# Attention in two stretches of values products a head pair, with eight places for probabilities

## The diff under test

The values are multiplied in two stretches of eight units a pair, behind the scores of units 1 and 9, and the last eight of the last pair behind its scores. Layer 0 has 8 places for probabilities: the two more lie in a weight slot at first and in a bias set from the middle of pair 4 on; layer 1 keeps 6. The shift stands behind two units of its stretch, and the sums ahead of its last unit. Each unit of scores has one maximum among its passes, and the three missing ones are made in pair 1. Work on ScalarE, VectorE and the DMA queue is placed anew around this, and the last two weight chunks of layer 0 are rounded on ScalarE behind unit 15 of the last pair.

```diff
--- before.py
+++ after.py
@@ -62,13 +62,12 @@
 UNITS = (2 * QT, KEY_T)
 ADDS = (2 * QT - 2, KEY_T - 1)
 PARTS = (2, 1)
-GROUPED = 4
 LATE = 3
 WARM_UP, MID, REWARM = 15, 1, 3
 
 
 ORDER = (list(range(QT)), [1, 2, 3, 0, 4])
-P_SLOTS = 6
+P_SLOTS = (8, 6)
 LAST = PAIRS - 1
 EARLY = 4
 
@@ -127,9 +126,9 @@
 
 
 
-BEFORE = [1] * 9 + [0, 0] + [1] * 5
+BEFORE = [1] * 2 * QT
 BEFORE_FIRST = [1] * 8 + [0, 0, 0] + [1] * 5
-BEHIND = [u in (1, 5) for u in range(2 * QT)]
+BEHIND_SECOND = [2 * (u == 1) + (u == 5) for u in range(2 * QT)]
 IN_V = 8
 SHIFT_AT = 9
 
@@ -140,7 +139,7 @@
     for q in range(p + 1):
         before = BEFORE if q else BEFORE_FIRST
         for e in range(u + 1 if q == p else 2 * QT):
-            n += before[e] + (BEHIND[e] if q else 0)
+            n += before[e] + (BEHIND_SECOND[e] if q == 1 else 0)
     return min(n, LAST * 2 * QT)
 
 
@@ -203,6 +202,12 @@
 
 THREE_FROM = units_before(0, LAST - 1) + 10
 EVERY_UNIT = [(f, p, u) for f in range(LAYERS) for p in range(PAIRS) for u in range(UNITS[f])]
+
+
+def prob_ring(ug):
+
+    first = units_before(1, 0)
+    return (ug - first) % P_SLOTS[1] if ug >= first else ug % P_SLOTS[0]
 
 
 def slot_at_unit(f, ug):
@@ -329,7 +334,7 @@
     in_b = m.put("in_b", [128, CT, TOKENS], F32R)
     x_norm = m.put("x_norm", [128, CT, TOKENS], at=one)
     xin = m.put("xin", [128, CT, TOKENS], at=one + 24 * KB)
-    prob = m.put("prob", [128, P_SLOTS, 2, HALF], at=one)
+    prob = m.put("prob", [128, P_SLOTS[1], 2, HALF], at=one)
 
 
     acc = m.put("acc", [128, 2, HALF], at=one + 24 * KB)
@@ -380,6 +385,7 @@
     raw.append(m.put("raw4", [128, CT, CHUNK], at=m.at + 6 * KB))
     w_lo.append(m.put("w_lo4", [128, CT, CHUNK], F32R, at=m.at + 6 * KB))
     m.at += 20 * KB
+    prob_more = [m.put(f"prob_more{n}", [128, 2, 2, HALF], at=at) for n, at in enumerate((slot_at[0], bias_at[0]))]
     b_hi, b_lo, b_hi_raw, b_lo_raw = [], [], [], []
     for s, at in enumerate(bias_at):
         b_hi.append(m.put(f"b_hi{s}", [128, TOKENS], F32R, at=at))
@@ -510,7 +516,11 @@
         return score[:, (n // 2 + f) % 2, n % 2, 0:CHUNK]
 
     def prob_at(ug, keys=128, queries=HALF):
-        return prob[0:keys, ug % P_SLOTS, :, 0:queries]
+
+        n = prob_ring(ug)
+        if n < P_SLOTS[1]:
+            return prob[0:keys, n, :, 0:queries]
+        return prob_more[int(ug >= units_before(0, LAST - 1) + QT)][0:keys, n - P_SLOTS[1], :, 0:queries]
 
     def in_halves(f):
 
@@ -543,11 +553,7 @@
             return 1
         if p == LAST:
             return 0 if h else 2
-        if p == LAST - 1 and h:
-            return 2
-        if h or p == 0:
-            return (2 * ((maxima_until(p + 1, 1) if h else maxima_until(p, 10)) - IN_V) + 2) % 3
-        return 2
+        return 2 if h or p else (2 * (maxima_until(0, 10) - IN_V) + 2) % 3
 
     def acc_at(f, p, h=0):
 
@@ -748,26 +754,27 @@
             for p in range(PAIRS):
                 if p:
                     broadcast(p - 1, 0)
-                pack(p, 1)
+                pack(p, 1, range(1))
                 if p:
                     gather(p - 1, 1)
+                pack(p, 1, range(1, 3))
+                if p:
+                    store(p - 1, 1)
+                    broadcast(p - 1, 1)
                 if p + 3 < PAIRS:
                     load_bias(p + 3)
-                if p:
-                    store(p - 1, 1)
-                if p == LAST - 1:
-
-                    sp.wait_ge(shift_mm, LAST + 1)
-                    weights(0, 9)
-                if p:
-                    broadcast(p - 1, 1)
                 if p == LAST:
                     sp.wait_ge(score_ok, unit_no(0, LAST, QT - 1))
                     weights(0, 10)
-                gather(p, 0)
                 if p < LAST:
                     pack(p + 1, 0, range(1))
+                gather(p, 0)
                 if p == LAST - 1:
+
+                    sp.wait_ge(shift_mm, LAST + 1)
+                    sp.wait_ge(pv_done, unit_no(0, LAST - 1, QT - 1))
+                    sp.wait_ge(added, add_no(0, LAST - 1, QT - 1))
+                    weights(0, 9)
                     all_packed(LAST - 1)
                     weights(0, 11)
                 store(p, 0)
@@ -822,7 +829,7 @@
                     for u in range(UNITS[f]):
                         ug = units_before(f, p) + u
                         t, a, b = unit_at(f, u)
-                        now = prob[:, ug % P_SLOTS, :, 0:b - a]
+                        now = prob_at(ug, 128, b - a)
                         before = adds_before(f, p)
                         if f == 0:
                             h, t = u // QT, u % QT
@@ -837,7 +844,7 @@
                             if t > 1:
                                 gp.wait_ge(added, before + h * half_adds(p) + t - 1)
 
-                            with_ = prob[:, (ug - 1) % P_SLOTS, :, :] if t == 1 else into
+                            with_ = prob_at(ug - 1) if t == 1 else into
                             nc.gpsimd.tensor_tensor(into, with_, now, ALU.add).then_inc(added, 1)
                             continue
                         if u == 0:
@@ -969,10 +976,12 @@
                 t, a, b = unit_at(f, u)
                 keys = keys_of(f, t)[1]
                 act.wait_ge(score_ok, ug + 1)
-                if ug >= P_SLOTS:
-                    act.wait_ge(pv_done, ug + 1 - P_SLOTS)
-                    act.wait_ge(added, add_no(*EVERY_UNIT[ug - P_SLOTS]))
-                    g, q, e = EVERY_UNIT[ug - P_SLOTS]
+                if ug >= P_SLOTS[f]:
+                    first = units_before(1, 0)
+                    ahead = first - 1 if first <= ug < first + P_SLOTS[1] else ug - P_SLOTS[f]
+                    g, q, e = EVERY_UNIT[ahead]
+                    act.wait_ge(pv_done, ahead + 1)
+                    act.wait_ge(added, add_no(g, q, e))
                     if g == 0 and q == LAST and e % QT > half_adds(LAST):
                         act.wait_ge(sum_mm, part_no(0, LAST, e // QT))
                 nc.scalar.activation(prob_at(ug, keys, b - a), score_at(slot_at_unit(f, ug))[0:keys, :, 0:b - a],
@@ -1031,28 +1040,40 @@
             for p in range(PAIRS):
                 ahead = p + 2 < PAIRS
                 for u in range(UNITS[0]):
+                    if u == 0 and p and ahead:
+                        bias_turn(p + 2, 0)
+                    if u == 8:
+                        if p < LAST:
+                            widen(p + 1)
+                        if p == 0:
+                            bias_turn(2, 0)
                     exponential(0, p, u)
-                    if ahead and u in ((1, 5) if p else (5, 9)):
-                        bias_turn(p + 2, int(u == (5 if p else 9)))
-                    if ahead and u == 9:
+                    if u == 1 and p and ahead:
+                        bias_turn(p + 2, 1)
                         bias_first(0, p + 2)
+                    if u == 1 and 0 < p < LAST:
+                        sums_copy(0, p - 1, 1)
                     if u == 1 and p:
                         out_copy(0, p - 1, 1)
-                    if p and u == (2 if p == LAST else 1):
-                        sums_copy(0, p - 1, 1)
+                    if u == 1 and p == LAST:
+                        weight_hi(0, QK_CHUNKS + V_CHUNKS)
                     if u == 3 and p:
                         out_hi(0, p - 1, 0)
-                    if u in (1, 13, 15) and p == LAST:
-                        weight_hi(0, QK_CHUNKS + V_CHUNKS + (1, 13, 15).index(u))
-                    if u == 8 and p < LAST:
-                        widen(p + 1)
-                    if u == 9 and 0 < p < LAST:
-                        sums_copy(0, p, 0)
+                    if u == 4 and p == LAST:
+                        sums_copy(0, p - 1, 1)
+                    if u == 15 and p == LAST:
+                        weight_hi(0, QK_CHUNKS + V_CHUNKS + 1)
+                        weight_hi(0, QK_CHUNKS + V_CHUNKS + 2)
                     if u == SHIFT_AT and p < LAST:
                         bias_hi(p + 1)
+                        if p == 0:
+                            bias_turn(2, 1)
+                            bias_first(0, 2)
+                        else:
+                            sums_copy(0, p, 0)
                     if u == 10 and p in (0, LAST):
                         sums_copy(0, p, 0)
-                    if u == 11:
+                    if u == (11 if p == LAST else 13):
                         out_copy(0, p, 0)
                     if u == 14 and 0 < p < LAST:
                         out_hi(0, p - 1, 1)
@@ -1204,6 +1225,8 @@
 
                 p, k = n // (2 * QT) + 1, n % (2 * QT)
                 t, part, _, _ = max_at(0, k)
+                if k == 0:
+                    dve.wait_ge(col_ok, p)
                 for h in range(2):
                     dve.wait_ge(half_mm, 2 * (n - IN_V) + h + 1)
                     nc.vector.reduce_max(max_part[:, t, part, h:h + 1], lot[:, (2 * (n - IN_V) + h) % 3, :], AX.X)\
```

(30 more changed lines are left out.)

## The computation

```python
def _L0_conv_ref(x, Wq, bq, Wk, bk, Wv, bv, Wp, bp, rel_h, rel_w):   # full attention
    q, k, v = heads(x @ Wq + bq), heads(x @ Wk + bk), heads(x @ Wv + bv)
    attn = jnp.einsum('bqd,bkd->bqk', q, k) / np.sqrt(HD)
    attn = (attn.reshape(b * NH, h, w, h, w)
            + rel_bias_h[:, :, :, :, None] + rel_bias_w[:, :, :, None, :]).reshape(b * NH, hw, hw)
    attn = jax.nn.softmax(attn, axis=-1)
    out = jnp.einsum('bqk,bkd->bqd', attn, v)
    ...
    return out @ Wp + bp

x = x + _L0_conv_ref(_gn(x), ...)
x = x + _L1_conv_ref(_gn(x), qkv_w, out_w)      # softmax over a 7 x 7 neighbourhood
```

## The kernel as it stood

| | before |
|---|---|
| time, median of 3 runs | 655.88 us (655.46 to 657.38) |
| profiled execution: time, span of the slowest core | 656.8 us, 655.0 us |
| spans of the 8 cores | 652.6 to 655.0 us |
| TensorE (PE) busy | 644.4 us, 98%, 4144 matmuls |
| VectorE (DVE), ScalarE (ACT), GpSimd (POOL) busy | 353.5, 275.4, 228.0 us |
| L1706, values products (both layers) | 504 matmuls |
| L1642, score products | 476 + 238 + 178 matmuls of the three largest groups |
| L978, exponentials | 119, mean 911 ns |
| L841, additions of probabilities | 38 of 2494 ns, 7 of 2642 ns, 30 of 2443 ns |
| L1209, maxima, 128x512 | 144 of 686 ns |
| L867, rounding of a weight chunk on ScalarE | 24 of 1482 ns |

### Its profile

The page is one execution under the profiler, slowest core; times in us unless marked ns, Lnnn a source line. Parts: engine busy times, 40 slices in busy tenths (PEclk is TensorE's granted clock), DMA queues, the critical chain, the costliest instruction groups (busy, mean ns, idle before and its releaser), DMA issues.

```text
span 655.0 us, 10306 instructions; the slowest of 8 cores (652.6 to 655.0 us)
## 1 busy us (share of the span) xinstructions
PE 644.4 (98%) x4144; PEld 463.8 (71%) x4144; DVE 353.5 (54%) x461; ACT 275.4 (42%) x323; POOL 228.0 (35%) x112
## 2 busy tenths in 40 slices
PE   9999999999999999999999998999999999999998
PEld 3777778888986555655556555558888989996676
DVE  5845433264555575766657633472677346516852
ACT  0533335233215856666565366440025212245530
POOL 0000000000005979787897879670020000006520
PEclk9999999999999999999999998999999999999999
DMA  8214545111035453462514436335502011121112
GB/s 252 90 48 177 130 153 135 48 50 49 1 65 87 67 102 70 73 107 42 104 35 80 67 89 152 84 100 146 208 0 97 24 74 50 49 66 48 35 49 96
DMA packets 51022, 55.68 MB, mean 85 GB/s; under 512 B 33824, under 2 KB 35872, under 8 KB 50976
## 3 DMA queue, kind: packets, MB, share of 16 engines
q1 hardware_dynamic: 50784, 54.91, 33.3%
q10 hardware_dynamic: 192, 0.13, 0.1%
HBM read 32.89 MB, written 7.91 MB: 62 GB/s over the span
## 4 chain that ended last, share of the span: by engine, by line
PE 85%; POOL 10%; ACT 2%; DVE 1%; issue 1%; POOLq 0%; ACTq 0%
PE score L1494 15%; PE score L1495 14%; PE score L1496 14%; PE lot L1706 11%; PE score L1642 11%; PE lot L1567 7%; POOL acc L841 7%; PE score L1736 3%; POOL acc_second L841 2%; PE lot L1726 2%; PE lot L1531 1%; PE lot L1494 1%; PE lot L1496 1%; PE lot L1495 1%; PE lot L1612 1%; ACT prob L978 1%
## 5 line engine op out<-in xcount | busy, mean ns | idle before, releaser
L978 ACT ACTIVATE prob<-score 128x1024 f32<-128x1024 f32 (+4 forms) x119 | 107.3, 911 | 79.2 <-PE score L1642 77.9
L1209 DVE TENSOR_REDUCE max_part<-lot 128x1 f32<-128x512 f32 x144 | 93.6, 686 | 45.2 <-PE lot L1567 41.2
L1706 PE MATMUL lot<-prob,v 128*64 128x512 f32 (+4 forms) x504 | 105.1, 548 | 0.0
L1642 PE MATMUL score<-q_hi,k_both 64*128 64x512 f32 (+4 forms) x476 | 102.7, 382 | 0.8 <-ACT prob L978 0.8
L841 POOL TENSOR_TENSOR acc<-acc,prob 128x1024 f32<-128x1024 f32 x38 | 94.8, 2494 | 13.8 <-ACT prob L978 8.9
L841 POOL TENSOR_TENSOR acc<-prob 128x1024 f32<-128x1024 f32 x7 | 18.5, 2642 | 188.5 <-ACT prob L978 183.9
L841 POOL TENSOR_TENSOR acc_second<-acc_second,prob 128x1024 f32<-128x1024 f32 x30 | 73.3, 2443 | 18.5 <-ACT prob L978 14.6
L1567 PE MATMUL lot<-k_both,q_hi 64*128 64x512 f32 (+2 forms) x240 | 75.9, 404 | 0.6 <-issue 0.3
L1642 PEld LDWEIGHTS score<-q_hi,k_both 64*128 64x128 f32 (+1 forms) x476 | 61.3, 184 | 20.4 <-issue 9.9
L1642 PE MATMUL score<-q_lo,k_both 64*128 64x512 f32 (+4 forms) x238 | 68.4, 364 | 0.0
L1706 PEld LDWEIGHTS lot<-prob,v 128*64 128x64 f32 (+1 forms) x504 | 31.6, 136 | 51.1 <-issue 39.0
(11 more groups left out here) (152 smaller groups left out, 1337.2 us busy)
## 6 DMA issues: line engine op xcount, KB each, us to landing
raw<-weights SPq DMA_DIRECT2D x24, 768.0 KB, 4.6
g_mem<-g SPq DMA_DIRECT2D x6, 1024.0 KB, 4.5
packed<-b_hi SPq DMA_DIRECT2D x96, 64.0 KB, 2.4
packed<-b_lo SPq DMA_DIRECT2D x96, 64.0 KB, 2.3
kept<-r_mem SPq DMA_DIRECT2D x24, 128.0 KB, 3.0
xr<-x_t SPq DMA_DIRECT2D x6, 512.0 KB, 6.8
xin<-x_t SPq DMA_DIRECT2D x5, 512.0 KB, 7.8
b_lo_raw<-g_mem SPq DMA_DIRECT2D x12, 128.0 KB, 3.7
```

What stands on the lines that cost most here:

```text
L978: nc.scalar.activation(prob_at(ug, keys, b - a), score_at(slot_at_unit(f, ug))[0:keys, :, 0:b - a], ACT.Exp, scale=SCALE).then_inc(prob_ok, 1)
L1209: nc.vector.reduce_max(max_part[:, t, part, h:h + 1], lot[:, (2 * (n - IN_V) + h) % 3, :], AX.X)\
L1642: return nc.tensor.matmul(out_of(h), w, x, start=(k == 0), stop=(k == parts - 1))
L1706: last = nc.tensor.matmul(lot[rows_of(h), bank, at:at + b - a], (v1 if f else v)[0:keys, t, p * 128 + 64 * h:p * 128 + 64 * h + 64], prob[ ...
```

## Timing with the edit

About level: a run takes 0.37% less time than it did.

| | before | after |
|---|---|---|
| time, median of 6 runs each | 655.92 us | 653.68 us |
| ratio, 95% interval | | 0.9963 (0.9950 to 0.9976) |
| profiled execution: time, slowest core's span | 656.8 us, 655.0 us | 653.07 us, 651.3 us |
| median core's span of that execution | 653.7 us | 650.1 us |

A forecast was written before the change was run, and what follows sets the result against it. TensorE was taken to bound the kernel: 655.9 - 4.4 (stretches) - 4.1 (GpSimd waits) + 0.5 (entries) + 1.8 (new waits) + 1.0 (ScalarE) = 650.7 us. The prediction given was 650.8 us, range 647.5 to 654.3 us.

The forecast's parts named there:

- TensorE bounds, and nothing but its work and waits counts: Through the heads of layer 0: TensorE, busy for 98% of the span, sets the time; other engines must keep up.
- the two late weight roundings: At the end: eight values units on TensorE (7.2 us) should cover two weight roundings on ScalarE (3.0 us).
- Twelve stretches fewer at 0.37 us: Values products in 12 stretches instead of 24, each costing 0.37 us at its edges beyond its products: 4.4 us gained.
- the extra entries: The shift and the sums, now apart, cost another entry in four pairs: an estimated 0.5 us lost.
- The waits for GpSimd, 4.1 us: TensorE's 4.1 us of waiting for GpSimd's sums should go, as the sums now stand behind seven values units.
- new ones in four or five pairs: At second halves' sums, GpSimd needs 17.6 us, TensorE 17.4: 0.4 us of waiting in four or five pairs, 1.8 us.
- ScalarE's copy and rounding cost 1.0 us: Output copy and rounding at units 13 and 14 of an unbroken stretch; ScalarE spares 0.35 us a unit: 1.0 us lost.
- the feared way: VectorE's maxima and GpSimd's additions fall behind; eleven later stretches each wait 1.0 us more: 661 us; slower had chance 0.09.

## Afterwards

### Why the prediction was right in direction and wrong in size

The main cause of what was measured: fewer switches between score passes and values products, and shorter waits for GpSimd's sums, made the median core 3.6 us faster (653.7 to 650.1 us). The time moved by only 2.2 us, because a chain of reciprocals through memory now comes too late: in the last pair of heads five of eight cores wait 1.2 to 1.7 us for ScalarE, single cores lose up to 1.1 us more in pair 3, and the slowest core counts. With ScalarE's rounding moved off that chain, and nothing else, the kernel took 651.84 us, against 653.68 us of the changed kernel and 655.6 to 655.9 us of the kernel before.

**TensorE bounds, and nothing but its work and waits counts: right.** It stayed at 98% busy, and from the last values product of layer 0 to the end the cores took 220.4 to 220.7 us before and after. So the eight values units at the end do cover the two late weight roundings.

**Twelve stretches fewer at 0.37 us, less 0.5 us for the extra entries, 3.9 us: about right.** On core 6 the eleven that fall between the first sums and the last values gave 1.2 us at the first score passes, 1.0 us at the last ones and 1.2 us in the runs of values products, 3.4 us with the extra entries already taken off, so some 3.7 us for twelve. With GpSimd's waits taken out of both kernels by additions that leave out half of their work (and the rounding moved in the changed one), the median core with stretches of eight was still 2.0 us faster (647.35 against 649.35 us), which agrees with these 3.4 us less the 1.4 us that the score passes lost, as told below. The Trainium skill, "TensorEngine Tiling (Array Packing)", Key Properties, says that a change of tiling mode drains TensorE. By that rule each switch between score passes (64 rows) and values products (64 columns) costs time, and the trace agrees: 0.10 us in, 0.11 us out, and 0.16 to 0.18 us within a run, whatever its length.

**The waits for GpSimd, 4.1 us, go, with 1.8 us of new ones in four or five pairs, net 2.3 us: about right in sum, wrong in place.** The 4.1 us were those of the slowest core; the others had 3.7 to 4.0 us. The new waits were taken from GpSimd needing 17.6 us where TensorE needs 17.4; by the terms given it is 17.5, and either way less than the 0.4 us a pair that was put down. The sums of the second halves wait 0.9 to 1.0 us in three pairs in all. But the last pair's first sums, of which the prediction said that their kind of wait should go, show a new one of 0.8 to 0.9 us on the cores that come there early. Net, 3.7 us became 1.8 us on core 6, so 1.9 us were gained.

**ScalarE's copy and rounding cost 1.0 us: a loss of that order came, but not shown to be theirs.** The stretches that hold both (at 264, 304 and 344 us) take about 11.12 us from the first to the last score pass, the one at 283 us that holds a rounding alone 11.07 us: the copy's place cost 0.05 us a stretch. Passes inside the stretches lost 1.8 us on core 6, and the maxima made alone in pair 1 another 0.7 us, partly made good by 1.1 us for five pass intervals fewer, as only three maxima stand alone where it had been eight. Together 1.4 us; what causes the 1.8 us stays open. Halving VectorE's reductions gave 0.7 us back, all of it at these three and at uneven waits; the ordinary stretch kept its 11.44 us. So the feared way, VectorE falling behind in every unbroken stretch by 1.0 us, did not come (its 661 us are 661.7 by its own terms); only behind the late product did it fall behind, on single cores.

**The step that failed: the sum treated the order of ScalarE, VectorE and the DMA queue in the last pair as free, and all cores as one.** VectorE's inversion had moved from unit 13 to unit 15, and the transfer of the sums behind eight packings. The reciprocals' way back is issued at 397.19 us, VectorE multiplies at 400.66, ScalarE waits 1.77 us for that with the exponentials in line behind it, and TensorE waits 1.74 us (core 4). The pieces were all in the diff; what was not asked is which instruction now stands ahead of an exponential and what that one waits for. The wait differs between cores, and the metric takes the slowest: before, the slowest core was about 0.4 us above the median one (time less the 1.8 us that it stands above the slowest span: 654.1 against 653.7), after, 1.8 us (651.9 against 650.1). With the rounding moved it was 0.9 us (650.0 against 649.15), and both parts, some 0.9 us each of the median core and of the spread, make up the 1.8 us. That kernel gained 3.8 us on the kernel before (655.6 to 651.84 us), against 5.1 us forecast: of the 2.9 us that were missing, this chain is 1.8 us.

That these waits come from lateness of the reciprocals is shown a second way: with their chain back at its old places, and the rounding left where it was, the uneven waits of pairs 3 and 4 went on all cores and the last pair's wait for ScalarE fell to 0.6 us or less. But the bias packings then came late, 0.9 us more between pairs 0 and 1 and 1.2 to 1.9 us more in the last pair, and the median core was 0.85 us slower than in the changed kernel (650.95 against 650.1 us). Of the two orders of the DMA queue each made one of the two late; a third was not tried. The time of that kernel, 656.15 us (ratio 0.9993), is not explained by the packings: its profiled execution took 652.97 us, and in seven of twelve executions single cores ended 2.5 to 4.7 us behind the median one.

Open: why single cores end some executions late. At a mean granted clock of 0.997, 7 of 48 spans of the changed kernel stand at 651.3 to 652.0 us, 0.9 to 1.9 us above the median core, and in four of six executions the slowest core is one of them; of 32 of the kernel with the rounding moved none has that clock. Two profiled cores with this mean clock show what it is made of, core 1 of the kernel before and core 4 of the same kernel with shorter additions (the column behind the busy times is the clock):

```profile
405.30:408.70 3.40, 3.40 (x18) 2.34 (x14) 2.76 (x1) 2.66 (x3) 3.26 (x2) 0.50 0.66 106
```

```profile
17.80:21.20 3.40, 3.40 (x6) 1.58 (x6) 1.07 (x5) 1.48 (x1) 0.71 (x1) 0.50 0.88 285
```

For 3.4 us TensorE ran at the lower of its two levels, 1.2 GHz, which costs an estimated 1.7 us, half of the 3.4. It had waited 1.76 us until 403.70 us on the one, 1.70 us until 17.41 us on the other. So a wait of over a microsecond can be followed by such a stretch, and taking the last pair's wait away fits that none was left. But such a wait is not enough: core 4 of the changed kernel waits 1.74 us and keeps a clock of 1.00, and in the kernel before, where every core waits 1.5 to 1.8 us, 5 of 200 spans have a mean clock of 0.997 or less. Nor does it cover cores that end 4 us late.

### What to carry to other kernels

Merging stretches of differently shaped products is worth the edges read at one of them, here 0.3 to 0.4 us each, and that sum came out (some 3.7 us against 3.9); what has to be walked through as well is each in-order queue around them, instruction by instruction, for one that now stands ahead of the critical work and waits for a transfer. On several cores a late transfer need not hit all alike, as here, so a wait of a microsecond on some cores is paid in full by the slowest. An operation whose result is not needed soon, as the rounding here, belongs behind the exponentials, not among them.

### What the runs showed of the hardware

VectorE's product of two operands from memory on the chip (128x512) took 0.7 to 2.9 us: a mean of 1970 ns beside GpSimd's full additions and of 733 ns when most of these were halved. The Trainium skill, "GPSIMD Engine Reference", Key points, says that GpSimd shares its memory interfaces with VectorE and contends with instructions that have two such inputs; by that rule the product is slow while additions run, and this case agrees.

Where VectorE held TensorE up by 15.6 us on one core, in the kernel with stretches of four and a late inversion, the granted clock was 0.97, 0.93, 0.91, 0.91 and 0.97 in the five stretches of 50 us from 200 to 450 us, and the profiled execution took 685.94 us, 33 us more than the changed kernel's 653.07 us. TensorE's waits on that core add up to some 20 us there, and the lower clock makes an estimated 15.5 us (50 us times what each of the five lacks to 1.00).

A wait of 1.70 or 1.76 us was followed on two cores by 3.4 us at a granted clock of 0.50; one of 1.74 us on another core was not.
